# Re-timing the squeeze-excite, the x statistics, the head and the last stores of a convolution block on one core

### Which function is being tuned?

```python
# layer 0: h = _gn(x) as (tokens, 768)
h = einsum(h, W1) + b1; h = gelu(_layernorm(h, g1, beta1))
h = einsum(h, W2) + b2; h = gelu(_layernorm(h, g2, beta2))
x = x + einsum(h, W3) + b3
# layer 1
y = _gn(x)                                # 32 groups
x_se = y.mean(axis=(2, 3)); x_se = einsum('bc,oc->bo', x_se, W) + b
x = x + y * hardsigmoid(x_se)[:, :, None, None]
```

### What was edited?

Five parts of the schedule are rewritten; the arithmetic is the same. `excite` of b goes by planes: planes 0 to 2 where half 0 was, the transfers of half 0 two steps later, planes 3, 4 and 5 in steps 1 and 2 of role 2, then the transfers of half 1. `x_stats` of planes 2 and 3 run in steps 5 and 6 of role 5, and the loads of planes 2, 3 and 4 start one step earlier. One turn of W2 moves from plane 0 to plane 2 of step (1, 1). In the head VectorE does all x statistics before the rest of the centring, and S1, S2 and the means of the biases come later. In the tail ScalarE copies the spread means from PSUM to SBUF in the order of LW, so that the rows are read contiguously, and the last image goes out in six transfers, four issued by SyncE and two by ScalarE.

```diff
--- before.py
+++ after.py
@@ -143,7 +143,7 @@
 
 
 W2_PIECES = ["W11", "W12", "W22", "S1", "S3", "S2", "S4"]
-W2_TURN = {(0, 7, 1): (0, 1), (1, 1, 0): (2, 3), (1, 3, 2): (4, 5), (1, 4, 1): (6, 7), (1, 5, 1): (8, 9),
+W2_TURN = {(0, 7, 1): (0, 1), (1, 1, 2): (2, 3), (1, 3, 2): (4, 5), (1, 4, 1): (6, 7), (1, 5, 1): (8, 9),
            (1, 6, 2): (10, 11)}
 W2_TAKE = {(0, 7): (0, 1), (1, 1): (2, 3), (1, 3): (4, 5), (1, 4): (6, 7), (1, 6): (10, 11)}
 W2_MAKE = {(1, 1): (0, 3), (1, 2): (3, 7), (1, 4): (7, 10), (1, 5): (10, 14), (1, 6): (14, 17), (1, 7): (17, 21)}
@@ -151,11 +151,12 @@
 W3_JOB = 2
 W3_MAKE = {0: 0, 1: 1, 2: 2, 3: 4, 4: 6, 5: 8, 6: 10, 7: 12}
 STAGES = 4
+END_DVE = 4
 N_W2 = 3 * FAST
 N_W3 = 4 * 3
 
 
-XS_LOAD = {(4, 8): (0,), (5, 1): (1,), (5, 4): (2,), (5, 5): (3,), (5, 7): (4, 5)}
+XS_LOAD = {(4, 8): (0,), (5, 1): (1,), (5, 3): (2,), (5, 4): (3,), (5, 6): (4,), (5, 7): (5,)}
 
 
 def program(nc, x, W1, b1, g1, beta1, W2, b2, g2, beta2, W3, b3, LW, Lb, out):
@@ -315,6 +316,7 @@
         prepped0 = sem("prepped0")
         diag_ready = sem("diag_ready")
         mean_made = sem("mean_made")
+        mean_copied = sem("mean_copied")
         rstd_ready = sem("rstd_ready")
         norm_ready = sem("norm_ready")
         gelu_ready = sem("gelu_ready")
@@ -544,16 +546,12 @@
                         if k == 6:
                             load_lw(2 * q - 1, 4, 6)
 
-            for o in range(T):
-                if o < HALF:
-                    sp.wait_ge(out_ready, T * (B - 1) + o + 1)
-                else:
-                    sp.wait_ge(out2_ready, o - HALF + 1)
-                for tile in range(TILES):
-                    sp.dma_start(out_v[B - 1, :, o:o + 1, tile * TOK:(tile + 1) * TOK],
-                                 grp[:, place(PAIRS - 1, "Yb"), tile, o:o + 1, :]).then_inc(end_stored, 16)
+            for o in range(END_DVE):
+                sp.wait_ge(out_ready, T * (B - 1) + o + 1)
+                sp.dma_start(out_v[B - 1, :, o, :].rearrange("p (a n) -> p a n", a=TILES),
+                             grp[:, place(PAIRS - 1, "Yb"), :, o, :]).then_inc(end_stored, 16)
             wait_stored(sp, B - 1)
-            sp.wait_ge(end_stored, 16 * T * TILES)
+            sp.wait_ge(end_stored, 16 * T)
 
         @code.tensor
         def _(pe):
@@ -669,12 +667,12 @@
                 for o in range(T):
                     mm = nc.tensor.transpose(wt_row(tc)[:, o * P:(o + 1) * P], rows(W1_RAW)[:, o, tc:C:T], ident[:])
                 mm.then_inc(wt_ready, 1)
+            gx_sum(0, 0)
+            gx_sum(0, 1)
             for m in range(2):
                 claim("small", b_read, m + 1)
                 pe.wait_ge(bstep, m + 1)
                 nc.tensor.matmul(small[:, 0:1], ones[:], wmean[:, 8 + m:9 + m], start=True, stop=True).then_inc(b_made, 1)
-            gx_sum(0, 0)
-            gx_sum(0, 1)
             for n in range(JOBS):
                 for k in range(1, steps(n) + 1):
                     step(n, k)
@@ -750,13 +748,17 @@
                 act.wait_ge(x_loaded[im % 2][i], 16 * (im // 2 + 1))
                 nc.scalar.activation(t, t, ACT.Identity, bias=gs[:, 0, 7:8], scale=gs[:, 0, 6:7]).then_inc(prepped, 1)
 
-            def excite(im, half):
+            def excite(im, first, end):
+
                 g = place(im // 2, "Yb" if im % 2 else "Ya")
                 act.wait_ge(gate_ready, im + 1)
-                for o in range(HALF * half, HALF * (half + 1)):
+                for o in range(first, end):
                     t = grp[:, g, :, o, :]
                     nc.scalar.activation(t, t, ACT.Identity, bias=se[:, 3, o:o + 1], scale=se[:, 2, o:o + 1]) \
                         .then_inc(out_ready, 1)
+
+            def send(im, half):
+                g = place(im // 2, "Yb" if im % 2 else "Ya")
                 act.wait_ge(out_ready, T * im + HALF * (half + 1))
                 for tile in range(TILES):
                     act.dma_start(out_v[im, :, HALF * half:HALF * (half + 1), tile * TOK:(tile + 1) * TOK],
@@ -828,6 +830,8 @@
                     if k == 1:
                         if late:
                             copy_out(n - 1, 3)
+                        if r == 2 and q > 0:
+                            excite(2 * q - 1, 3, 4)
                         high(n, 2)
                         if late:
                             square(n - 1, 3)
@@ -835,18 +839,21 @@
                             high_w1(2)
                     if k == 2:
                         copy_out(n, 0)
+                        if r == 2 and q > 0:
+                            excite(2 * q - 1, 4, 5)
                         high(n, 3)
                         if late:
                             ln_var(n - 1, 0)
                         if r == 2 and q > 0:
-                            excite(2 * q - 1, 1)
+                            excite(2 * q - 1, 5, 6)
+                            send(2 * q - 1, 1)
                     if k == 3:
                         if late:
                             ln_var(n - 1, 1)
                         high(n, 4)
                         square(n, 0)
                         if r == 1 and q > 0:
-                            excite(2 * q - 1, 0)
+                            excite(2 * q - 1, 0, 3)
                     if k == 4:
                         high(n, 5)
                         copy_out(n, 1)
@@ -859,6 +866,8 @@
                         high(n, 6)
                         if late:
                             gelu(n - 1, 1)
+                        if r == 1 and q > 0:
+                            send(2 * q - 1, 0)
                         if r == 0 and q > 0:
                             prep(2 * q + 1, 1)
                             prep(2 * q + 1, 2)
@@ -913,35 +922,42 @@
                     if r == 4 and k == 6:
                         gelu(n - 1, 2)
                     if r == 5 and k == 6:
-                        excite(2 * q, 0)
+                        excite(2 * q, 0, 3)
+                        send(2 * q, 0)
                     if k == 7 and (r == 4 or nxt):
                         high(n + 1, 1)
                     if r == 4 and k == 7:
                         gelu(n - 1, 3)
                     if r == 5 and k == 7:
-                        excite(2 * q, 1)
+                        excite(2 * q, 3, 6)
+                        send(2 * q, 1)
 
             for n, v in enumerate((b1, b2, b3, g1, g2, beta1, beta2, Lb)):
                 act.dma_start(vec[:, n, :], v.rearrange("(p t) -> p t", p=P)).then_inc(vec_loaded, 16)
-            for tc in range(HALF + 1):
+            for tc in range(T):
                 take_row(tc)
             high_w1(0)
-            for tc in range(HALF + 1, T):
-                take_row(tc)
-            high_w1(1)
             prep(0, 0)
             high(0, 0)
+            high_w1(1)
             high(0, 1)
             for n in range(JOBS):
                 if fast(n):
                     job_fast(n)
                 else:
                     job_plain(n)
+            act.wait_ge(mean_made, 1)
+            act.wait_ge(xstat_ready, 12 * B)
+            nc.scalar.activation(xs[:, 0:C].rearrange("p (j t) -> p t j", t=T),
+                                 products[:].rearrange("p a b -> p (a b)")[:, 0:C].rearrange("p (t j) -> p t j", t=T),
+                                 ACT.Copy).then_inc(mean_copied, 1)
             act.wait_ge(gate_ready, B)
-            for o in range(HALF, T):
+            for o in range(END_DVE, T):
                 t = grp[:, place(PAIRS - 1, "Yb"), :, o, :]
                 nc.scalar.activation(t, t, ACT.Identity, bias=se[:, 3, o:o + 1], scale=se[:, 2, o:o + 1]) \
                     .then_inc(out2_ready, 1)
+                act.wait_ge(out2_ready, o - END_DVE + 1)
+                act.dma_start(out_v[B - 1, :, o, :].rearrange("p (a n) -> p a n", a=TILES), t).then_inc(end_stored, 16)
 
         @code.gpsimd
         def _(pool):
@@ -1251,6 +1267,7 @@
                 n = 0
                 low_w1(2)
                 low(n, 2)
+                t_sum(n, 3)
                 s_sum1(2, "S3", "W11", "W21", ALU.subtract)
                 low(n, 3)
                 t_sum(n, 4)
@@ -1386,6 +1403,8 @@
                             normalise(n - 1, k - 4)
                         else:
                             squeeze(im, 2 * (k - 4), 2 * (k - 3))
+                            if nxt and k == 5:
+                                x_stats(q, 2)
                     if k == 6:
                         if r == 4:
                             normalise(n - 1, 2)
@@ -1393,16 +1412,15 @@
                         else:
                             squeeze(im, 4, 6)
                             gate(im)
+                            if nxt:
+                                x_stats(q, 3)
                         if r == 4 or nxt:
                             low(n + 1, 0)
-                        if r == 5 and nxt:
-                            x_stats(q, 2)
                     if k == 7:
```

(41 more changed lines are left out.)

### Where does the old version spend its time?

One profiled execution on the slowest core, in us unless ns is written; L12 is line 12 of the kernel. 1 busy time (PEld: TensorE's weight loads), 2 busy tenths in 40 slices (PEclk: granted clock), 3 DMA queues, 4 the chain that ended last, 5 costly groups with the idle time before them and its releaser, 6 DMA issues.

```text
span 2400.2 us, 26315 instructions
## 1 busy us (share of the span) xinstructions
PE 2292.6 (96%) x9876; PEld 1823.3 (76%) x9876; DVE 1856.8 (77%) x2208; ACT 1371.5 (57%) x1480; POOL 107.1 (4%) x108
## 2 busy tenths in 40 slices
PE   5879999999999999999999999999999999999995
PEld 4668787777877777777887778777787777877784
DVE  7888678787787878786878768787678787787755
ACT  4667535764367724776356753577535774377721
POOL 0000000000000000000000000000000000000000
PEclk8989999999999999999999999999999999999998
DMA  6687757657577657765587465956757766577642
GB/s 233 217 296 247 261 182 294 232 205 278 173 264 252 245 196 260 249 247 200 195 302 257 176 217 196 343 195 217 266 186 286 242 224 250 205 268 262 221 147 105
DMA packets 175086, 557.55 MB, mean 232 GB/s; under 512 B 32496, under 2 KB 40944, under 8 KB 141680
## 3 DMA queue, kind: packets, MB, share of 16 engines
q1 hardware_dynamic: 149808, 508.65, 59.1%
q10 hardware_dynamic: 25152, 47.21, 5.5%
HBM read 483.94 MB, written 71.74 MB: 232 GB/s over the span
## 4 chain that ended last, share of the span: by engine, by line
PE 47%; issue 32%; DVE 9%; DMA 6%; ACT 3%; POOL 2%; SPq 0%; ACTq 0%; POOLq 0%; DVEq 0%
PE products L657 16%; PE products L659 15%; PE products L660 15%; DMA xs<-in_x 3%; DMA bc<-r_dram 2%; DVE grp L1058 2%; POOL scal L966 1%; PE small L571 1%; DMA r_dram<-scal 1%; DVE grp L1072 1%; DVE a_lo L998 1%; DVE ystat L1081 1%; DVE grp L1024 1%; ACT grp L704 1%; ACT a_hi L727 1%
## 5 line engine op out<-in xcount | busy, mean ns | idle before, releaser
L657 PE MATMUL products<-a_hi,wr 128*128 128x512 f32 x3168 | 1254.8, 396 | 40.2 <-DVE grp L1033 20.2
L659 PE MATMUL products<-a_hi,wr 128*128 128x512 f32 x3168 | 1238.4, 391 | 0.0
L660 PE MATMUL products<-a_lo,wr 128*128 128x512 f32 x3168 | 1237.0, 390 | 0.0
L657 PEld LDWEIGHTS products<-a_hi,wr 128*128 128x128 f32 x3168 | 597.9, 189 | 227.5 <-issue 95.8
L998 DVE TENSOR_TENSOR a_lo<-grp,a_hi 128x1536 fp32r<-128x1536 f32 x288 | 505.3, 1754 | 317.3 <-ACT a_hi L727 310.0
L727 ACT ACTIVATE a_hi<-grp 128x1536 fp32r<-128x1536 f32 x288 | 426.8, 1484 | 512.0 <-DVE grp L1024 278.0
L660 PEld LDWEIGHTS products<-a_lo,wr 128*128 128x128 f32 x3168 | 597.4, 189 | 126.4
L659 PEld LDWEIGHTS products<-a_hi,wr 128*128 128x128 f32 x3168 | 597.9, 189 | 118.5
L743 ACT ACTIVATE grp<-grp,vec 128x512 f32<-128x512 f32 x384 | 284.2, 804 | 191.7 <-DVE grp L1058 191.6
L1058 DVE TENSOR_TENSOR grp<-grp,bc 128x1536 f32<-128x1536 f32 x128 | 220.9, 1751 | 70.6 <-DMA bc<-r_dram 70.5
L704 ACT ACTIVATE grp<-products,vec 128x512 f32<-128x512 f32 x384 | 235.0, 679 | 2.3 <-PE products L660 2.0
(11 more groups left out here) (100 smaller groups left out, 564.3 us busy)
## 6 DMA issues: line engine op xcount, KB each, us to landing
wr<-w_dram SPq DMA_DIRECT2D x249, 1152.0 KB, 8.7
grp<-in_x SPq DMA_DIRECT2D x64, 768.0 KB, 12.9
grp<-in_x SPq DMA_DIRECT2D x32, 1536.0 KB, 13.4
out<-grp ACTq DMA_DIRECT2D x60, 768.0 KB, 7.4
xs<-in_x SPq DMA_DIRECT2D x42, 512.0 KB, 8.5
bc<-r_dram SPq DMA_DIRECT2D x64, 256.0 KB, 5.1
xs<-in_L_conv_W SPq DMA_DIRECT2D x35, 384.0 KB, 14.5
sq<-in_L_conv_W SPq DMA_DIRECT2D x32, 384.0 KB, 12.7
```

The source lines that it names most:

```text
L657: nc.tensor.matmul(acc, hi, a_hi[:, a, c, :], start=(fresh and c == 0), stop=False, skip_group_check=True)
L659: nc.tensor.matmul(acc, lo, a_hi[:, a, c, :], start=False, stop=False, skip_group_check=True)
L660: mm = nc.tensor.matmul(acc, hi, a_lo[:, a, c, :], start=False, stop=(c == HALF - 1), skip_group_check=True)
```

### What were the times without the change?

| what | value |
|---|---|
| median of 3 runs | 2405.89 us (2403.22 to 2406.34) |
| profiled execution, its own time | 2401.93 us |
| its span | 2400.2 us |
| TensorE busy | 2292.6 us (96%) |
| VectorE busy | 1856.8 us (77%) |
| ScalarE busy | 1371.5 us (57%) |
| granted TensorE clock, mean | 0.985 |
| first product of job 0 | at 37.89 us |
| last product of job 47 | at 2368.62 us |

### What happened to the run time?

The edit hardly moved the run time (+0.4%).

| | median of 8 runs | lowest to highest |
|---|---|---|
| before | 2406.53 us | 2401.3 to 2409.65 |
| after | 2414.95 us | 2410.34 to 2421.13 |

The ratio is 1.004 (95% interval 1.0026 to 1.0053), about 8 us more, and outside the predicted range of 2381 to 2404 us. The profiled execution after took 2419.51 us and the one before 2401.93 us, so the two traces differ by 17.6 us, twice what the medians do. The traces are used for where time went, the medians for how much.

What follows compares the result with a forecast made beforehand. TensorE, busy 96% of the span, was taken to bound the middle. 2405.9 - 10 (middle) - 3 (W2) - 0 (head) - 3 (tail) = 2390; with 3 us held back, 2393 us, range 2381 to 2404.

Steps and rivals of the forecast that it cites:

- Splitting the excite fills idle ScalarE time, and its transfer issues leave the stretch in which the reciprocal deviations travel by DMA; half of the L1033 wait: Middle: excite by planes, with its 2.2 us transfer issues gone from that stretch, saves half of TensorE's 20.2 us wait.
- The 2.2 us: Middle: the time taken for the excite's transfer issues, said to leave the stretch where the reciprocal deviations travel.
- 7 pairs times 1.5 us, -10 us: Middle: later statistics of b's x and the excite split into planes together save 1.5 us in each of 7 pairs.
- The 9.29 us: Middle: VectorE's claimed wait for a plane of x in one pair; TensorE lost about 1 us per pair there.
- The first half of b's store leaves later and the next layer's sum waits for it: Slower side, chance 0.10: t_sum waits for the store, stalling TensorE 2 us per pair; VectorE head costs 2 us more.
- 2412 us: Time given for the slower side (0.10): 2 us stall per pair, 2 us in the head, no gain elsewhere.
- Head "0 us, plus or minus 2": Head: group statistics about 3 us earlier, other work moved before steps 3 to 5, VectorE without spare time: 0 us.
- Turn of W2 "-3 us": Turning W2's second pair of halves two planes later takes about 3 us of TensorE's 9.9 us wait behind ScalarE.
- Tail "-3 us": Tail: six rows from 1.49 to 0.95 us with a 1 us copy, -2 us; six transfers on two queues, -1 us.

### Why was the prediction wrong?

**The main cause.** The change issued 1.5 MB of output (half 1, that is planes 3 to 5 of image b) earlier, in front of a 2 KB store that starts the layer-norm chain of the next job. In the layer-2 job of the first image of each pair, ScalarE used to apply the gate to three planes (3.5 us) between the two layer-norm variances, and its two output transfers left 0.3 us behind the small store of the reciprocal deviations. With two of the planes moved forward they leave 1.9 us ahead of it (3.1 in one pair). In eight profiled kernels with seven such jobs each, the small store took 3.0 to 5.1 us in all 29 jobs where it was issued first and 6.2 to 8.2 us in all 27 where the bulk was. The median job took 47.1 us in the one case and 51.2 us in the other: 28 of the 29 took 45.5 to 49.3 us and one 51.6; 22 of the 27 took 49.7 to 53.3 us and five 47.5 to 49.0. With those transfers alone put back behind the second variance the changed kernel went from 2414.95 to 2401.75 us; with the planes of half 1 and their transfers moved, and nothing else, the kernel before went from 2405.37 to 2421.98 us.

**Where the time went.** The seven layer-2 jobs of image a took 361.2 us and not 335.6. Of these 25.6 us, 7.6 are longer waits of TensorE behind an add on VectorE (20.6 us after 13.0), 7.4 longer waits behind ScalarE's copy-out (8.3 after 0.9), and about 9, an estimate, the clock: after such a wait the granted clock was 0.50 in six of the seven jobs, for 60 matmuls against 16 before, each 0.43 us from the next and not 0.23. The waits for the copy-out look like the bulk transfers landing late, since the copy-out needs their place. They are the late store too, but for one. In pair 3 after:

```profile
1057.09 1.85 ACT L702 ACTIVATE grp<-products,vec 128x512 f32<-128x512 f32 x3 [2.35 <-DMA out<-grp]
1060.70 1.76 DVE L1074 TENSOR_TENSOR grp<-grp,bc 128x1536 f32<-128x1536 f32 x1 [7.48 <-DMA bc<-r_dram]
1062.49 2.23 ACT L741 ACTIVATE grp<-grp,vec 128x512 f32<-128x512 f32 x3 [3.56 <-DVE grp L1074]
1064.63 1.82 ACT L702 ACTIVATE grp<-products,vec 128x512 f32<-128x512 f32 x3
1065.44 0.47 PE L655 MATMUL products<-a_hi,wr 128*128 128x512 f32 x1 [1.12 <-ACT grp L702]
```

The copy-out that waited 2.35 us for the transfers held nobody up, for ScalarE idled 3.56 us again behind it. TensorE waited for the next copy-out, which stands behind the gelu, which waits for the normalisation, which waits for what the small store brings (`bc<-r_dram`). Six of the seven waits, 6.7 of the 8.3 us, are of this kind. Only in pair 5 did TensorE wait (1.65 us) for the copy-out that the transfers held.

The kernel before shows the same thing by itself. In its pair 4 the deviations were issued 1.1 us behind the transfers (ScalarE's queue, then SyncE's):

```profile
1331.10 0.92 ACTq L762 DMA_DIRECT2D out<-grp  x2
```

```profile
1332.16 0.32 SPq L441 DMA_DIRECT2D r_dram<-scal  x1
1332.85 0.85 SPq L436 DMA_DIRECT2D scal<-bc  x1
1338.64 0.32 SPq L449 DMA_DIRECT2D bc<-r_dram  x1
```

The store took 6.5 us and the job 51.2 us, where its six neighbours took 46.7 to 49.2. The row was there to be read before the change: the schedule stood 0.3 us from this edge.

In 19 of the 27 late cases the small store landed within 0.3 us of the first of the two big transfers. That fits a rule of the Trainium skill, page "DMA: Bandwidth & Descriptors", section "Queues, rings and completion order": a semaphore increment is a strongly ordered write, which lands only after every earlier write of that DMA engine, across its queues. The other eight are pair 4 of each kernel, where it landed 0.8 to 3.1 us after the first transfer, so the runs support the rule but don't prove it, and sharing of bandwidth alone isn't excluded.

**Point by point.**

- "Splitting the excite fills idle ScalarE time, and its transfer issues leave the stretch in which the reciprocal deviations travel by DMA; half of the L1033 wait" was the step that failed. Of half 0 it may be true: with its transfers put back where they were the kernel took 2419.72 us, about 5 us more, which is not clear of noise. For half 1 it had the sign wrong: those transfers stayed in the stretch and moved from behind the small store to in front of it. The wait for the add (L1033, then L1049) grew from 20.2 to 31.5 us. I counted what ScalarE's queue spends on an issue and not what the issued bytes do to the transfer behind them. The 2.2 us was no measure of these issues either: two issues take 2.24 us at 2355.40 us in the last job, and 0.92 us in the stretch that I meant.
- "7 pairs times 1.5 us, -10 us" for the middle: it came to about +11 us (+16.6 for half 1 and about -6 for half 0, 0 for the statistics of x, each from a kernel with that part alone or put back). The 9.29 us that I called a wait of VectorE is the time that the transfer of the plane took; VectorE's longest wait for one was 5.9 us. The statistics did remove what I named: TensorE's waits for them fell from 9 to 2, but the seven that went were 4.0 us and not 11.2; the others lie in the head and in pair 0. The gain went into another ordering of the same kind. A plane of x is loaded ahead of the small round trip of the channel means; VectorE's wait for it went from 3.8 to 21.9 us with this part alone, the gate and store of a came later, and weights queued on SyncE behind the next load of x held TensorE for 15.8 us after 6.4.
- "The first half of b's store leaves later and the next layer's sum waits for it", the way I gave for the other side, exists (VectorE waits 4.7 us in five sums, 2.4 of them in pair 5) but isn't the main cause: with half 0 put back the kernel takes no less time. In pair 5 it shows: in the three profiled kernels that send half 0 later VectorE waited 2.4 to 3.1 us there and the job took 51.6 to 53.3 us, against 46.8 to 50.6 us in the other five. My 2412 us was close to the measured time by luck, and by a wrong sum: 2 us in each of seven pairs and 2 us more, with no gain elsewhere, make 2422.
- Head "0 us, plus or minus 2": the first product came 4.6 us earlier, not about the same time, but VectorE makes the sixth low part of W1 at 66.28 us after 66.43, and pair 0 took 2.8 us more. Most of it was given back, as I had argued, since VectorE has the same work in front of steps 3 to 5.
- Turn of W2 "-3 us": the waits at the turns are 9.2 us (5.8 and 3.4, one in each of the two PSUM banks) after 9.9, and step 3 of the second job took 13.0 us after 8.4. Pair 0 as a whole gained nothing.
- Tail "-3 us": -1.3 us. The rows went from 1.49 to 0.95 us as forecast, but the copy took 1.51 us and not 1, so this gave -1.6 us. The transfers gave nothing: from the end of the gate 10.9 us before (2389.28 to 2400.2) and 11.1 us after (2406.72 to 2417.8), for 3.1 MB either way. Twelve issues in 7.2 us were not what bound them. Head, turn and tail alone measured -3.5 us where I had said -6.

**What stays open.** Which property of the transfer engines makes the small store late, order or shared bandwidth, is open, as said. So is why five jobs took under 50 us although their store was late, and whether half 0 later gains on the whole. That the late store alone can cost the 4 us is shown by pair 4 of the kernel before, where the transfers landed 10.8 us into the job's step 3, as in its neighbours, and only the store was late; a run that moved the transfers far enough back to land late with the store on time in every pair wasn't made.

### What carries over to other kernels?

When bulk transfers move, list the small transfers on which the next chain depends and look at who is issued first, on every queue; behind 1.5 MB a 2 KB store took 7 us and not 4. Moving bulk 2 us forward across the small store cost some 4 us per job. A wait of 2 to 3 us on TensorE can cost more than itself: look at the granted clock and the distance of the matmuls behind it. If the trace before has one period that is slower than the others, read why before changing anything: here it was the main effect of the change, in one pair of seven.

### What did the runs show of the hardware?

- A small store on SyncE's queue depends on what ScalarE's queue issued just before it: 3.0 to 5.1 us when issued first, 6.2 to 8.2 us when two transfers of 768 KB were ahead of it, with no case in between.
- ScalarE's queue doesn't keep a transfer behind the activations in program order unless a semaphore does. In the kernel with the transfers behind the second variance the transfer was issued at 1047.97 us and the variance (0.68 us long) began at 1047.96; placed two operations later still, behind a high part and a square of 1.5 us each, it left 3.4 to 3.6 us into the job's step 3 in five pairs of seven and not 3.2, ahead of both or beside the first of them.
- TensorE's granted clock fell to 0.50 around every wait of 2.9 to 3.0 us but one in the layer-2 jobs of image a after (six of seven), and around two of 2.1 and 3.0 us of the seven waits before; matmuls of 512 columns then started 0.43 us apart and not 0.23.
- Six transfers of 512 KB on two queues took as long as twelve of 256 KB on one, about 11 us for 3.1 MB from the end of the gate. The windows of the changed kernel give the rate (window, length, then busy us and instructions of PE, PEld, DVE, ACT and POOL, granted clock, DMA share, GB/s):

```profile
2406.70:2417.80 11.10, 0.00 (x0) 0.00 (x0) 2.98 (x4) 2.48 (x2) 0.00 (x0) 0.50 0.77 283
```

The Trainium skill, page "DMA: Bandwidth & Descriptors", section "Issuing engines are not separate DMA queues", says that all issuing engines share the same 16 DMA engines; these times agree with that.
